# A Mamba block and an attention block in one kernel: the norm behind the scan in halves, the attention sums folded into the projection weights

## What was changed

1. Norm behind the scan: `out_proj`, clamp, mean, centre, squares, variance, `Ln`/`Exp`, scale, add and the statistics work on halves of 512 pixels (`(b, c)`), interleaved on each engine; all six kinds of it are made once for each of four halves instead of once for each of two images.
2. Attention: `vk` (128x128, masked to its heads) is transposed (`turn`) and multiplied into the projection weights (`fold`, 128x256), giving `FOLDED`, one matrix for each group and image. The denominators of 16 heads come from a matmul with 32 columns, four of them (two images, two halves) side by side in one bank of PSUM; one `Ln` and one `Exp` serve all four. `spread` brings the reciprocals back to 128 rows by a matmul over 32 rows, and q is multiplied by them in place. The numerator matmuls are gone; the projection reads q and `FOLDED`.
3. The stores of the q chunks of tile 2 are issued one by one between the gathers of tile 4, not all four behind them.

```diff
-        def attend_pair(u):
-            return (3, 0)[u % 2] if u < 8 else 3 if u == 8 else (1, 2, 3)[(u - 9) % 3]
-        def attended(u):
-            p, k, b, c = u // 8, u // 4 % 2, u // 2 % 2, u % 2
-            return b, p + 2 * k, c
+        def group_of(s):
+            return s % 2, s // 4 + s // 2 % 2 * 2
         def projected(v):
             return v // 8, v // 4 % 2, v // 2 % 2, v % 2
+        def project_bank(v):
+            return bank(0, v % 2) if v < 8 else bank(1 + v // 2 % 2, v % 2)
+        def spread_bank(a, b, c):
+            return bank(3, c) if a == 3 and b == 0 else bank(0, c)
...
+            steps = {(0, 0): [("fold", 1), ("raw", 6)], (0, 1): [("qkv", 7)], (0, 2): [("raw", 7)], (0, 3): [("qkv", 8)],
                      (1, 0): [("raw", 8)], (1, 1): [("qkv", 9)], (1, 2): [("raw", 9)], (1, 3): [("qkv", 10)],
-                     (2, 1): [("states", 2), ("qkv", 11)], (2, 2): [("states", 3)],
-                     (4, 0): [("attend", 0), ("attend", 1)], (4, 1): [("attend", 2), ("attend", 3)],
-                     (4, 2): [("attend", 4), ("attend", 5)], (4, 3): [("attend", 6), ("attend", 7), ("states", 4)],
-                     (5, 0): [("project", 0), ("project", 1), ("states", 5)], (5, 1): [("states", 6), ("attend", 8)],
-                     (5, 2): [("project", 2), ("project", 3), ("states", 7)], (5, 3): [("project", 4), ("project", 5)]}
+                     (2, 1): [("states", 2), ("qkv", 11)], (2, 2): [("states", 3), ("turn", 2)], (2, 3): [("fold", 2), ("turn", 3), ("den", 0)],
+                     (3, 0): [("fold", 3), ("states", 4), ("spread", 0)], (3, 1): [("states", 5), ("turn", 4), ("spread", 1)],
+                     (3, 2): [("fold", 4), ("turn", 5), ("den", 1)], (3, 3): [("fold", 5), ("spread", 2)],
+                     (4, 0): [("spread", 3)], (4, 1): [("den", 2)], (4, 2): [("spread", 4)], (4, 3): [("spread", 5)],
+                     (5, 0): [("project", 0), ("project", 1)], (5, 1): [("states", 6), ("project", 2)],
+                     (5, 2): [("states", 7), ("turn", 6), ("project", 3)], (5, 3): [("fold", 6), ("turn", 7), ("project", 4)]}
             return steps.get((n, j), [])
-        LAST = [("attend", 9), ("attend", 10), ("project", 6), ("project", 7), ("attend", 11), ("attend", 12), ("attend", 13),
-                ("project", 8), ("project", 9), ("attend", 14), ("project", 10), ("project", 11), ("attend", 15)] + [("project", v) for v in range(12, 16)]
+        LAST = [("fold", 7), ("project", 5), ("project", 6), ("project", 7), ("den", 3), ("begin", 8), ("begin", 9), ("begin", 10), ("begin", 11),
+                ("spread", 6), ("spread", 7)] + [("end", v) for v in range(8, 12)] + [("project", v) for v in range(12, 16)]
...
+                if n == 4:
+                    store_q(2 * CHUNKS)
                 take_patches(one, 0)
                 take_patches(two, 0)
+                if n == 4:
+                    store_q(2 * CHUNKS + 1)
                 load_taps(n)
                 if n < 5:
                     store_patches(n * 2 + 3)
+                if n == 4:
+                    store_q(2 * CHUNKS + 2)
                 take_patches(one, 1)
                 take_patches(two, 1)
                 if n < 4:
                     store_patches(n * 2 + 4)
                 if n == 4:
-                    for j in range(CHUNKS):
-                        store_q(2 * CHUNKS + j)
+                    store_q(2 * CHUNKS + 3)
...
-            squares(2)
-            pixel_rstd(2)
-            squares(3)
+            out_squares(0, 0)
+            out_squares(0, 1)
+            out_rstd(0, 0)
+            out_rstd(0, 1)
+            out_squares(1, 0)
+            out_rstd(1, 0)
             group_rstd(2)
-            pixel_rstd(3)
+            out_squares(1, 1)
+            out_rstd(1, 1)
...
+            def turned(s):
+                act.wait_ge(S["vt_ps"], s + 1)
+                if s >= 2:
+                    act.wait_ge(S["gw_ps"], s - 1)
+                act.activation(VKT[s % 2], bank(3, s % 2)[:, C:C + P], ACT.Copy).then_inc(S["vt_rd"], 1)
+            def folded(s):
+                b, w = group_of(s)
+                act.wait_ge(S["gw_ps"], s + 1)
+                if w % 2:
+                    act.wait_ge(S["qkv_ps"], B * QT)
+                act.activation(FOLDED[w][b], bank(3, s % 2)[:, 0:C], ACT.Copy).then_inc(S["gw_rd"], 1)
+            def reciprocal(a):
+                act.wait_ge(S["den_ps"], a + 1)
+                if a:
+                    act.wait_ge(S["bc_ps"], 2 * a)
+                act.activation(DEN, bank(0, 0), ACT.Ln, bias=EPSA[:, :]).then_inc(S["den_ln"], 1)
+                act.wait_ge(S["den_ln"], a + 1)
+                act.activation(DEN, DEN, ACT.Exp, scale=-1.0).then_inc(S["den_rd"], 1)
...
+            def out_mean(b, c):
+                pe.wait_ge(S["op_rd"], 4 * b + 2 * c + 2)
+                if b:
+                    pe.wait_ge(S["on_cent"], 2 * c + 2)
+                for t in range(CT):
+                    mm = pe.matmul(bank(2, c), ONES, XO[:, b, t, c * HALF:(c + 1) * HALF], start=(t == 0), stop=(t == CT - 1))
+                mm.then_inc(S["on_mu_ps"], 1)
+            def out_var(b, c):
+                pe.wait_ge(S["on_sq"], 4 * b + 2 * c + 2)
+                if b:
+                    pe.wait_ge(S["on_lnv"], c + 1)
+                else:
+                    pe.wait_ge(S["op_rd"], 4)
+                for t in range(CT):
+                    mm = pe.matmul(bank(3, c), ONES, SQO[:, b, t, c * HALF:(c + 1) * HALF], start=(t == 0), stop=(t == CT - 1))
+                mm.then_inc(S["on_var_ps"], 1)
...
+            out_proj(0, 1, 0)
+            out_mean(0, 0)
+            out_proj(0, 1, 1)
+            out_proj(1, 0, 0)
+            out_mean(0, 1)
+            out_var(0, 0)
+            out_proj(1, 0, 1)
+            out_var(0, 1)
+            out_proj(1, 1, 0)
+            out_mean(1, 0)
+            out_proj(1, 1, 1)
+            out_var(1, 0)
+            out_mean(1, 1)
             group_mean(2)
             group_var(2)
-            pe.wait_ge(S["ln_lnv"], 3)
-            pixel_var(3)
-            pe.wait_ge(S["ln_cent"], 4 * CT)
+            out_var(1, 1)
...
+            def turn(s):
+                pe.wait_ge(S["vkm_rd"], s + 1)
+                pe.transpose(bank(3, s % 2)[:, C:C + P], VKM[s % 2], IDENT).then_inc(S["vt_ps"], 1)
+            def fold(s):
+                b, w = group_of(s)
+                pe.wait_ge(S["vt_rd"], s + 1)
+                pe.wait_ge(S["ks_rd"], s + 1)
+                pe.wait_ge(S["wpr_rd"], 1)
+                pe.matmul(bank(3, s % 2)[:, 0:C], VKT[s % 2], WPR[:, w, :], start=True, stop=True).then_inc(S["gw_ps"], 1)
+            def denominators(a):
+                w = a // 2 + a % 2 * 2
+                pe.wait_ge(S["ksum_rd"], 2 * a + 2)
+                if a == 0:
                     pe.wait_ge(S["pad_rd"], 4 * B * QT)
+                else:
+                    pe.wait_ge(S["o_rd"], 4 * a)
+                if a == 3:
+                    pe.wait_ge(S["pr_rd"], 8)
                 if w < 2:
-                    pe.wait_ge(S["q_rd"], 8 * w + 4 * b + 4)
+                    pe.wait_ge(S["q_rd"], 8 * w + 8)
                 else:
                     for slot in range(3):
                         pe.wait_ge(ld_q[slot], stored(slot, CHUNKS * (3 * (w - 2) + 3)))
-                for k in range(2):
-                    mm = pe.matmul(bank(attend_pair(u), k), VKS[u // 2 % 4][:, k, :], QR[b][:, w, c * HALF:(c + 1) * HALF], start=True, stop=True)
-                    mm.then_inc(S["nd_ps"], 1)
-            def project(v):
+                for b in range(B):
+                    for c in range(2):
+                        at = 64 * b + 32 * c
+                        mm = pe.matmul(bank(0, 0)[at:at + 32, :], KSUM[:, (2 * a + b) % 6], QR[b][:, w, c * HALF:(c + 1) * HALF], start=True, stop=True)
+                mm.then_inc(S["den_ps"], 1)
+            def spread(i):
+                a, b = divmod(i, B)
+                pe.wait_ge(S["den_rd"], a + 1)
+                if a == 3:
+                    pe.wait_ge(S["gw_rd"], 8)
+                elif b:
+                    pe.wait_ge(S["o_rd"], 4 * a + 2)
+                for c in range(2):
+                    at = 64 * b + 32 * c
+                    mm = pe.matmul(spread_bank(a, b, c), SPREAD[at:at + 32, :], DEN[at:at + 32, :], start=True, stop=True)
+                mm.then_inc(S["bc_ps"], 1)
+            def project(v, kinds=(0, 1)):
                 p, b, c, m = projected(v)
-                pe.wait_ge(S["o_rd"], 8 * p + 4 + 2 * b + c + 1)
                 if v == 0:
-                    pe.wait_ge(S["o_rd"], 8)
-                if v >= 2:
+                    pe.wait_ge(S["o_rd"], 12)
+                elif 2 <= v < 8:
                     pe.wait_ge(S["pr_rd"], v - 1)
-                for k in range(2):
+                elif 8 <= v < 12:
+                    pe.wait_ge(S["cv_rd"], CHUNKS * QT)
```

(173 more changed lines are left out.)

127 lines of the change are left out of this document (30 added, 97 removed).

## The program it belongs to

```python
x = x + _L0_conv_ref(_gn(x), ...)      # Mamba block: scan over the 1024 pixels
x = x + _L1_conv_ref(_gn(x), ...)      # linear attention, 32 heads of 8, then a convolution path
...
# end of the Mamba block
out = y @ out_proj_w.T
out = _clamp(out)
out = _layernorm(out, ones, zeros)     # over the 256 channels of each pixel
return _clamp(out)
...
# attention block; 64 heads: 32 from qkv itself, 32 from the 5x5 convolution of qkv
q = relu(t[:, :, :DIM]); k = relu(t[:, :, DIM:2 * DIM]); v = t[:, :, 2 * DIM:]
v = concatenate([v, ones_like(v[:, :, :1])], axis=2)
vk = einsum('bhdn,bhen->bhde', v, k)
out = einsum('bhde,bhen->bhdn', vk, q)
out = out[:, :, :-1] / (out[:, :, -1:] + EPS_ATT)
out = einsum('bchw,oc->bohw', out, proj_w)
out = out * inv[None, :, None, None] + (bn_beta - bn_mean * inv)[None, :, None, None]
```

## Baseline

| what | value |
|---|---|
| time, median of 3 | 752.98 us (748.43 to 754.15) |
| the profiled execution: its own time, its span | 746.26 us, 744.5 us |
| busy in the span: PE, DVE, ACT, POOL | 665.7 (89%), 484.9 (65%), 411.2 (55%), 376.7 us (51%) |
| the chain that ended last: PE, POOL, ACT, DVE, issue, DMA | 66%, 10%, 8%, 8%, 4%, 3% |
| mean granted TensorE clock | 0.982 of full speed |
| last matmul of `out_proj` (L1161) ends | 505.5 us |
| `qkv(0)` (L1307) begins, `qkv(3)` begins | 521.0, 536.6 us |
| last convolution chunk (L1226) ends | 706.3 us |
| last projection (L1294) ends | 740.0 us |

### Profiler output for the unedited kernel

How to read it: one execution, slowest core, us unless ns; L and a number is a source line. 1 busy time by engine, 2 the same in 40 slices (tenths; PEclk the granted TensorE clock), 3 DMA queues, 4 the chain that set the end, 5 groups by cost and what they waited for, 6 DMA issues and landing times.

```text
span 744.5 us, 25491 instructions
## 1 busy us (share of the span) xinstructions
PE 665.7 (89%) x11540; PEld 458.5 (62%) x11540; DVE 484.9 (65%) x400; ACT 411.2 (55%) x790; POOL 376.7 (51%) x143
## 2 busy tenths in 40 slices
PE   1799986989989998999999999896899997799997
PEld 1334333779877997788987898342455554446543
DVE  5598858689989997998999899336711111123344
ACT  1435789897766776687787664021655341153031
POOL 1000248699988997898999898330001322221000
PEclk9999999999999999999999999999999999799999
DMA  7950262500262204313401000420689999850102
GB/s 201 89 50 4 79 175 88 144 14 19 68 156 60 61 18 116 89 46 105 114 18 47 18 19 4 157 47 2 146 195 226 234 224 191 140 87 15 29 15 113
DMA packets 81236, 67.44 MB, mean 91 GB/s; under 512 B 36232, under 2 KB 65928, under 8 KB 81128
## 3 DMA queue, kind: packets, MB, share of 16 engines
q1 hardware_dynamic: 80168, 65.46, 39.8%
q10 hardware_dynamic: 960, 0.35, 0.2%
HBM read 47.15 MB, written 16.57 MB: 86 GB/s over the span
## 4 chain that ended last, share of the span: by engine, by line
PE 66%; POOL 10%; ACT 8%; DVE 8%; issue 4%; DMA 3%; SPq 1%; POOLq 0%; DVEq 0%; ACTq 0%
PE PS L1112 22%; PE PS L1226 8%; PE PS L1134 5%; POOL X L550 5%; PE PS L996 5%; PE PS L1307 4%; PE PS L1294 4%; PE PS L1281 3%; PE PS L1161 3%; POOL arena L550 2%; POOL WIN L550 2%; PE PS L968 2%; PE PS L1131 2%; PE PS L1249 2%; PE PS L976 1%
## 5 line engine op out<-in xcount | busy, mean ns | idle before, releaser
L550 POOL TENSOR_TENSOR X<-X,spare 128x2048 f32<-128x2048 f32 x32 | 146.6, 4584 | 20.9 <-DVE X L1537 10.9
L1112 PE MATMUL PS<-mid,arena 128*32 128x128 f32 x4096 | 137.2, 273 | 7.5 <-issue 5.8
L1112 PEld LDWEIGHTS PS<-mid,arena 128*32 128x32 f32 x4096 | 121.3, 110 | 19.8 <-issue 12.8
L1112 PE MATMUL PS<-WPR,arena 128*32 128x128 f32 x2048 | 129.1, 273 | 4.8 <-issue 2.5
L1112 PE MATMUL PS<-APROD,arena 128*32 128x128 f32 x2048 | 128.6, 273 | 2.5 <-issue 2.5
L1112 PEld LDWEIGHTS PS<-WPR,arena 128*32 128x32 f32 x2048 | 112.3, 110 | 15.8 <-issue 8.5
L1112 PEld LDWEIGHTS PS<-APROD,arena 128*32 128x32 f32 x2048 | 110.9, 110 | 2.5 <-issue 2.0
L798 ACT ACTIVATE arena<-arena,small 128x512 f32<-128x512 f32 (+1 forms) x150 | 99.5, 712 | 19.5 <-DVE X L1537 10.9
L575 POOL TENSOR_TENSOR arena<-arena,PWR 128x512 f32<-128x512 f32 x36 | 37.4, 1068 | 94.4 <-PE PS L1226 94.3
L1226 PE MATMUL PS<-arena 128*64 128x256 f32 x576 | 69.3, 390 | 9.7 <-DVE arena L1629 9.7
L550 POOL TENSOR_TENSOR WIN<-WIN,spare 128x2048 f32<-128x2048 f32 x16 | 73.3, 4582 | 8.8 <-DVE WIN L1537 6.8
(11 more groups left out here) (180 smaller groups left out, 1143.4 us busy)
## 6 DMA issues: line engine op xcount, KB each, us to landing
arena<-patch_rows SPq DMA_DIRECT2D x48, 324.0 KB, 6.7
arena<-dt_rows SPq DMA_DIRECT2D x56, 256.0 KB, 4.0
patch_rows<-arena SPq DMA_DIRECT2D x12, 648.0 KB, 8.0
X<-in_x SPq DMA_DIRECT2D x4, 1024.0 KB, 7.4
dt_rows<-arena SPq DMA_DIRECT2D x8, 512.0 KB, 2.6
spare<-c_rows SPq DMA_DIRECT2D x64, 64.0 KB, 2.2
tap_rows<-WPR SPq DMA_DIRECT2D x24, 88.0 KB, 7.4
small<-tap_rows SPq DMA_DIRECT2D x12, 176.0 KB, 8.8
```

The source lines that it names most:

```text
L550: pool.tensor_tensor(HB[s % 4], HB[s % 4], CROW[:, k % 2:k % 2 + 1, :].broadcast_to([P, QN, HALF]), ALU.mult).then_inc(S["g_rd"], 1)
L1112: mm = pe.matmul(PS[32 * n:32 * n + 32, 4 + i, j * P:(j + 1) * P], DXT[:, DT_ * b + g, 4 * h + j, 32 * i:32 * i + 32], DIAGB[k % 2][n][:, ...
```

## On the chip

The kernel now needs 4.1% less time.

The changed kernel takes 721.34 us in the median of four runs (719.30 to 723.09), the kernel before 752.39 us (748.43 to 754.15, with one run more than above): a ratio of 0.9593, 95% interval 0.9545 to 0.9642, 31 us less.

What follows compares the result with a forecast made beforehand. From 500 us on the kernel was taken as bound by PE, except where PE stands idle. Norm 8, q stores 10 and fold 4 us sum to 22 off 753: 731 us, with 723 to 741 us in 8 of 10 cases.

Steps and rivals of the forecast that it cites:

- the norm in halves: From last output projection to second group norm: 8.8 us of PE idle on the chain; halves bring qkv(3) about 8 us earlier.
- the fold: Attention: 16 units costing 27.6 us go, 25 us of new work comes; with a shorter tail, 4 us less.
- the q stores: PE's one 9.7 us wait for a chunk's buffer: stores between gathers land before it is needed, 10 us less with clock.
- the spread: Attention, within the fold: 16 spreads added at 0.86 us each, 13.8 us in all.
- the denominators: Attention, within the fold: 1.3 us for four matmuls, half cost as in the convolution's 64-column pairs, 5.2 us in all.
- The transposes: Attention, within the fold: 8 transposes added, 0.63 us for two, 2.5 us in all.
- the folds: Attention, within the fold: 8 folds added at about 0.45 us each, 3.5 us in all.
- The tail: Behind the last chunk: shorter, as less work is left there; counted within the fold's 4 us, no size of its own.
- The way to the other side: Stores collide with gathers in full DMA queues, chunks wait, norm gains nothing: 760 us; slower by over 1% had chance 0.03.

## Afterwards

### Why the prediction was right in direction and missed the time

The kernel went from 752.4 to 721.3 us, 31 less, because PE, the engine it is bound by, has less to do and stands idle less. Behind the first output projection the traces show 27.2 us less: 12.6 of idle time (30.3 to 17.7 us) and 14.6 of busy time (246.0 to 231.5). The largest single term is 11 us of work: the attention matmuls took 27.6 us, and what the fold puts in their place takes 16.6. The largest wait that went is the one of 9.7 us for a store of q. Adding the parts one after another gives, in the traces: the norm in halves 5.6 us, the fold then 13.5, the q stores then 8.1. The medians say 6.0, 17.6 and 6.0, each uncertain by some 3 us. In the other order, with the q stores first, the fold is worth 15.6 us in the traces, so its worth depends on what stands beside it.

**The fold, forecast at 4 us, gave 13.5.** This is the step that failed. The fold multiplies the attention sums into the projection weights and brings the reciprocals of the denominators back to 128 rows by matmuls over 32 rows, the spreads. The exchange was read rightly (16 attention units of 1.72 us go; spreads, folds, transposes and denominators come), but the sum of what comes was forecast at 25 us and measured 16.6. The largest error is the spread: each of 16 matmuls was priced like a full one, 0.86 us, 13.8 in all. The trace shows 1.06 us for a pair and 1.08 for the last four, 7.4 us in all. They run side by side, each on its own 32 rows of the array: with both matmuls of a pair put on the same rows a pair took 1.91 us and the kernel 726.3 us, 5.0 more. The forecast did allow an overlap for the denominators (5.2 us, 4.1 measured), after the convolution's 64-column pairs; it did not ask the same of the spreads. The transposes were 0.9 us for 2.5; the folds were 4.2 for the 3.5 forecast.

The Trainium skill, page "TensorE: Matmul & The Clock Gate", section "Part 3: Packing small matmuls — row/col tiling", says that matmuls whose operands lie on different groups of 32 rows run at the same time. This case's traces agree: 1.06 us for two on different rows against 1.91 for two on the same.

11 us of the 13.5 are this exchange (27.6 less 16.6). PE's idle time fell by 3.4 us more (27.0 to 23.6): the fold's steps shortened the q wait from 9.2 to 4.6 us even with the stores left where they were, and some short waits went, but 1.3 us ahead of the last denominators, 1.0 ahead of the last projections and 0.9 ahead of the first convolution chunk came. The rest of PE's work took some 1 us longer, by the first convolution chunk at half clock. The tail, the time behind the last convolution chunk, was forecast to be shorter and is: 31.1 us for 38.2, part of it by the exchange.

**The q stores, forecast at 10 us, gave 8.1 in the trace and 6.0 in the medians.** The mechanism was right: stores of q issued between the gathers land before their buffer is needed. The wait of 9.7 us is gone and the clock of that stretch is full. Put back alone in the changed kernel, the old order of the stores brings a wait of 4.6 us and 1.4 us of lower clock behind it; the other 2 us of the 8.1 lie at the first convolution chunk, which these stores do not reach. Alone, on the kernel before, they gave 7.3 us, as 2.9 us of wait came up again three chunks later and the chunk behind it ran slower; the fold fills that place with work, and filled 4.6 us of the old wait too. So what the two share may be counted only once. The way to the other side, that the stores would collide with gathers in full DMA queues, did not come about in the changed kernel: the DMA share is 1.10 there, and no chunk waits.

**The norm in halves, forecast at 8 us, gave 5.6 alone and 4.3 in the full change.** The forecast named the idle time behind the scan rightly, but took nearly all of it (8.8 us) as gained, and not all of it goes. Waits of PE there of 4.3, 3.0, 2.2 and 0.5 us became 2.2, 1.9 and 1.6; the clock still falls (0.66 from 510 to 520 us), and the last variance takes 3.78 us, where four records of the same size, those of the last mean, take 1.88 at full clock 6 us before. The second image's statistics are indeed ready 9 us earlier counted from the first output projection (55.4 us for 64.6), but PE has to finish qkv(0) to qkv(2) first, and its program had the group mean behind them. With the group mean taken up at once qkv(3) began another 3.1 us earlier, and the end came only 0.6 us earlier in the trace, as the first convolution chunk then waited 2.6 us.

That chunk waits for its patches. In all four traces with the wait it begins 0.1 us behind the landing of their last gather (557.4 and 557.5 us in the changed kernel). SyncE issues the stores and gathers in order, and gets to the store of qkv(3)'s patches hardly earlier when qkv(3) itself is early: by 0.6 us, while the patches were written 3.2 us earlier. This queue is the next limit there.

Of the 9 us by which the gain was larger than forecast (31 for 22), the parts account for 5 in the traces: 9.5 more from the fold, 2 less from the stores, 2.4 less from the norm. So two terms that were forecast too high took off some of the error of the fold. The other 4 us lie between the traces and the medians; the timed runs of the kernel before had a granted clock 0.005 to 0.009 below that of its trace, which is an estimated 2.5 to 6 us, but which stretches lost it stays open.

### What to carry to other kernels

Before pricing small matmuls one by one, look at which rows and columns of the array each pair uses. Here two or four on different groups of 32 rows took 1.06 and 1.08 us, four on different groups of 32 columns 1.00, and two on the same rows 1.91; that turned a swap of nearly equal sums (25 us for 27.6) into a gain of 11. A wait in a stream that is otherwise full is worth its length only once, and two changes near it share it. An earlier input moves the end only as far as the in-order stream behind it and the next transfer allow; read which wait would end last after the change, not only which did before.

### What was not expected of the hardware

A VectorE multiply with both operands in SBUF stretched beside GpSimd. In the timelines of the full change the pair of halves multiplied at 494.57 us took 3.10 us, an equal pair at 501.25 us took 1.27; GpSimd ran a string of multiplies until 497.1 us, through nearly all of the first, and nothing through the second:

```profile
494.57 3.10 DVE L1673 TENSOR_TENSOR mid<-mid 128x512 f32<-128x512 f32 x2 [1.93 <-ACT mid L648]
...
501.25 1.27 DVE L1673 TENSOR_TENSOR mid<-mid 128x512 f32<-128x512 f32 x2
...
490.47 6.64 POOL L589 TENSOR_TENSOR arena<-arena,PWR 128x512 f32<-128x512 f32 x6
```

The Trainium skill, page "SBUF — State Buffer", section "Who interferes with whom", has this as a rule: a VectorE instruction with two SBUF inputs contends with a GpSimd instruction that reads SBUF, since its second input comes through the read interface that the two share. The two pairs agree with it; no run here isolates it. The stretched pair lies on the chain that ended last, but it cost little: between it and 510.7 us PE had no wait over 0.3 us.

A wait of 2.9 us was enough for the next 24 records of the convolution to take 3.68 instead of 2.74 us (the granted clock was 0.83 from 642 to 652 us in that kernel), so this wait cost about a third more than its length. Such a cost is not fixed: behind waits of 4.6 and 9.7 us the next 24 records took 4.16 and 4.84 us, and behind the wait of 2.6 us ahead of the first convolution chunk, with the early group mean, the granted clock stayed at 1.00 (554.5 to 560 us).
